# A two-layer gated cross-attention kernel: low halves in small pieces, more weight buffers, attention products of layer two in pairs, and new orders on every engine

### What does this kernel compute?

```python
x = x + tanh(g_xattn[0]) * xattn0(layernorm(x), ctx, wq, wk, wv, wo, wk_ctx, wv_ctx, q_norm_w, k_norm_w)
x = x + tanh(g_ffn[0])   * down(sparsify_2to4(silu(n @ w_gate) * (n @ w_up)))      # n = layernorm(x)
x = x + tanh(g_xattn[1]) * mha(layernorm(x), ctx, ctx)                             # no projections
x = x + tanh(g_ffn[1])   * bit_linear(gelu(bit_linear(layernorm(x), w1, b1)), w2, b2)
# xattn0: 16 query heads of 128, 4 key heads; keys and values from ctx and from n;
#   RMS norm over each head times a weight, then RoPE (own tokens only), scores/sqrt(128), causal softmax, @ wo
# mha: 16 heads of 32, causal with -10000, queries 256 x keys 256
# bit_linear: RMS norm, activations rounded to 8-bit steps, sign(w)*mean|w|, plus b
```

### What does the change do?

It rewrites 557 lines into 926. What it does:

- The first five weight pieces are loaded and split in two or four parts, and TensorE waits for parts. Low halves on GpSimd are made in four instructions of 128 x 512 for each piece, spread between its other work.
- Each table of the setup has its own semaphore in place of one for all; the weighted tables are made on GpSimd; the query cosines are no longer loaded twice.
- Both token blocks are projected together for each quarter of a piece. 30 products of constants run first, and more single products of unused result are put among the first attention units.
- Keys and queries are scaled by their inverse RMS while they are turned (eight products by head, VectorE), so the exponential takes the negated maximum as it is: the bias instruction of L1304 goes.
- Four more raw buffers for weights in the later part, and loading of them starts earlier.
- Layer two: scores and values of two units are made together, the products of the units alternating; four buffers for transposed probabilities, in place of two.
- The bias b1 of the first quantised product is added by a one-row product on TensorE, ahead of the product, in place of eight VectorE instructions of L1535; gelu reads PSUM and scales. Two of the eight squares go to VectorE; the filler products (keep_clock) of the tail are fewer.
- The order of every engine is written anew.

```diff
...
+EARLY = {"kc": 4, "vc": 2, "k": 2, "q0": 2, "v": 2}
+DVE, POOL = "dve", "pool"
+SHARED = {"kc": ((DVE, 1),) * 4, "vc": ((DVE, 2),) * 2, "k": ((DVE, 2),) * 2, "q0": ((DVE, 2),) * 2,
+          "v": ((DVE, 2), (POOL, 1), (POOL, 1))}
...
+RAW_LATE, RAW_A, RAW_B, RAW_C, RAW_D = 3, 4, 5, 6, 7
+RAW_OF = {"g2": RAW_LATE, "u2": RAW_D, "w10": RAW_A, "g3": RAW_B, "u3": RAW_C, "w11": RAW_LATE, "w12": 0, "d0": 2, "d1": RAW_B,
+          "w13": 1, "w20": RAW_LATE, "d2": 0, "d3": 2, "w21": 1, "w22": RAW_LATE, "w23": 2}
...
+    def second_part(eng, name, j):
+        e, width = shares(name)[j]
+        k = sum(n for _, n in shares(name)[:j])
+        own = slice(k, k + width)
+        await_first(eng, name, k + width - 1)
+        eng.tensor_tensor(lo_of(name)[:, own, :], raw4(name)[:, own, :], hi_of(name)[:, own, :].bitcast(F32),
+                          ALU.subtract).then_inc(w_second_pool if e == POOL else w_second_dve, 1)
...
+        def load_parts(name):
+            n, parts = position(name), EARLY[name]
+            to, before = raw_at(n), before_in_raw(n)
+            if before is not None:
+                sp.wait_ge(w_first, before + 1)
+                await_second(sp, ORDER[before])
+            for j in range(parts):
+                cols = slice(j * PIECE // parts, (j + 1) * PIECE // parts)
+                arrived = w_arrived[to] if j == parts - 1 else part_arrived[name, j]
+                sp.dma_start(raw[to][:, cols], io["weights"][n, :, cols]).then_inc(arrived, 16)
...
-        sp.dma_start(k_cos[:], io["c_cos_tok"]).then_inc(setup, 16)
-        sp.dma_start(k_sin[:], io["c_sin_tok"]).then_inc(setup, 16)
-        load_piece(2)
-        sp.dma_start(q_cos[:], io["c_cos_tok"]).then_inc(setup, 16)
-        sp.dma_start(q_sin[:], io["c_sin_tok"]).then_inc(setup, 16)
-        sp.dma_start(qw[:], io["L0_xattn_q_norm_w"].partition_broadcast(P)).then_inc(setup, 16)
-        sp.dma_start(by_sin[:, 0:P], io["c_diag_mask"]).then_inc(setup, 16)
-        sp.dma_start(gates[:, 0:2], io["g_xattn"].partition_broadcast(P)).then_inc(setup, 16)
-        sp.dma_start(gates[:, 2:4], io["g_ffn"].partition_broadcast(P)).then_inc(setup, 16)
-        sp.dma_start(later[:], io["c_later"]).then_inc(setup, 16)
-        for n in range(3, len(ORDER)):
+        sp.dma_start(kw[:], io["L0_xattn_k_norm_w"].partition_broadcast(P)).then_inc(kw_arrived, 16)
+        load_parts("k")
+        sp.dma_start(k_cos[:], io["c_cos_tok"]).then_inc(angles_arrived, 16)
+        sp.dma_start(k_sin[:], io["c_sin_tok"]).then_inc(angles_arrived, 16)
+        load_parts("q0")
+        sp.dma_start(qw[:], io["L0_xattn_q_norm_w"].partition_broadcast(P)).then_inc(qw_arrived, 16)
+        sp.dma_start(by_sin[:, 0:P], io["c_diag_mask"]).then_inc(mask_arrived, 16)
+        load_parts("v")
+        load_piece(5)
+        sp.dma_start(gates[:, 0:2], io["g_xattn"].partition_broadcast(P)).then_inc(gates_arrived, 16)
+        sp.dma_start(gates[:, 2:4], io["g_ffn"].partition_broadcast(P)).then_inc(gates_arrived, 16)
+        sp.dma_start(later[:], io["c_later"]).then_inc(later_arrived, 16)
...
 
-        for t in range(TT):
-            layer_norm(t)
+        def key_tables():
+            pool.wait_ge(angles_arrived, 2 * 16)
+            pool.wait_ge(kw_arrived, 16)
+            for angle, tab in ((k_cos, k_cos_w), (k_sin, k_sin_w)):
+                pool.tensor_tensor(tab, angle[:], kw[:].rearrange("p (a d) -> p a d", a=1).to_broadcast([P, TT, HD]),
+                                   ALU.mult).then_inc(key_tables_done, 1)
+        def query_tables():
+            pool.wait_ge(qw_arrived, 16)
...
         for u in range(UNITS):
-            if u in pieces_at:
-                second_of(pool, pieces_at[u])
-            for hd in range(GROUP):
-                norm(u, hd)
-            if u + 2 < UNITS:
-                queries(u + 2)
+            if u in pieces_at: second_part(pool, pieces_at[u], 0)
+            if 1 <= u and u + 1 < UNITS: add_queries(u + 1)
+            if u in pieces_at: second_part(pool, pieces_at[u], 1)
+            norm(u, 0)
+            if u in pieces_at: second_part(pool, pieces_at[u], 2)
+            norm(u, 1)
+            norm(u, 2)
...
+        def project_both(name, banks, full, k):
+            s_hi, s_lo = (ct_hi, ct_lo) if name in ("kc", "vc") else (nt_hi, nt_lo)
+            await_second(pe, name, k)
+            for i in range(TT):
+                t = slice(i * P, (i + 1) * P)
+                last = three_passes(pe, banks[i][:], [(s_hi[:, k, t], s_lo[:, k, t], hi_of(name)[:, k, :], lo_of(name)[:, k, :])],
                                     start=k == 0, stop=k == DC - 1)
-            last.then_inc(full, 1)
+                if k == DC - 1:
+                    last.then_inc(full, 1)
...
+        def warm_up():
+            pe.wait_ge(warm_set, 1)
+            for _ in range(30):
+                pe.matmul(Q[:], junk[:, 0, :], junk[:].rearrange("p h d -> p (h d)"), start=True, stop=True)
+        def keep_started():
+            pe.wait_ge(v_done, TT)
+            pe.wait_ge(kt_done, 2 * TT)
+            pe.matmul(Y[0][:], k_hi[:, 0, 0:P], k_hi[:, 0, :], start=True, stop=True)
...
+        warm_up()
+        context_keys(0)
+        context_keys(1)
+        context_keys(2)
+        context_keys(3)
+        tokens(0)
+        context_values(0)
+        tokens(1)
+        context_values(1)
+        context_values(2)
+        turn_keys(0)
+        context_values(3)
+        own_keys(0)
...
         for u in range(UNITS):
             prior, ahead = u >= 1, u + 2 < UNITS
+            if u == 0: keep_started()
             scores(u, 0)
             scores(u, 1)
-            if ahead:
-                project(u + 2, 0)
-            if prior:
-                turn_probs(u - 1, 0)
-                turn_probs(u - 1, 1)
-            if u >= 2:
-                sum_heads(u - 2, 0)
+            if u == 1: keep_started()
+            if u == 0: keep_started()
+            if u == 0: keep_started()
+            if u == 0: keep_started()
+            if prior: turn_probs(u - 1, 0)
+            if u == 1: keep_started()
+            if u >= 2: sum_heads(u - 2, 0)
+            if prior: turn_probs(u - 1, 1)
+            if u == 0: keep_started()
+            if u == 0: keep_started()
+            if u == 0: keep_started()
...
+        def scores1(pair):
+            t = 2 * pair // E1
+            keys, units1 = (t + 1) * P, (2 * pair, 2 * pair + 1)
             pe.wait_ge(qt_done, t + 1)
-            after(pe, exp1_done, 2 * (n - 2))
+            if pair == 0:
+                pe.wait_ge(unseen_set, 4)
+            after(pe, exp1_done, 2 * (2 * pair - 1))
             for i in range(2):
-                c = heads_of(e)[i] // 4
-                last = pe.matmul(S1[n % 3][:, i * L:i * L + keys], qt[t][rows, c, :], ctT[rows, c, 0:keys],
-                                 start=True, stop=True)
-            last.then_inc(S1_full, 1)
+                for n in units1:
+                    e = n % E1
+                    r, c = e % 4, heads_of(e)[i] // 4
+                    rows = slice(r * HD1, (r + 1) * HD1)
+                    last = pe.matmul(S1[n % 3][:, i * L:i * L + keys], qt[t][rows, c, :], ctT[rows, c, 0:keys],
+                                     start=True, stop=True)
...
+        def values1(pair):
+            t, units1 = 2 * pair // E1, (2 * pair, 2 * pair + 1)
+            pe.wait_ge(pt1_done, 2 * pair + 2)
+            if pair == 0:
+                pe.wait_ge(ctx_arrived, 16)
+            if 2 * pair == E1:
                 pe.wait_ge(sv_done, 1)
-            for i, hd in enumerate(heads_of(e)):
-                c, r = divmod(hd, 4)
+            for i in range(2):
                 for kb in range(t + 1):
-                    last = pe.matmul(O1[t][r * HD1:(r + 1) * HD1, c * P:(c + 1) * P], ctx[:, kb, hd * HD1:(hd + 1) * HD1],
-                                     pt1[n % 2][:, i, kb, :], start=kb == 0, stop=kb == t)
-            last.then_inc(PV1_done, 1)
+                    for n in units1:
+                        hd = heads_of(n % E1)[i]
+                        c, r = divmod(hd, 4)
+                        last = pe.matmul(O1[t][r * HD1:(r + 1) * HD1, c * P:(c + 1) * P], ctx[:, kb, hd * HD1:(hd + 1) * HD1],
+                                         pt1[n % 4][:, i, kb, :], start=kb == 0, stop=kb == t)
+                        if i == 1 and kb == t:
...
+        def turn_factors(t):
+            pe.wait_ge(per_done, t + 1)
+            if t == 1:
+                pe.wait_ge(exp1_done, 2 * 2 * E1)
+            pe.transpose(RQ[t], per_from_q[:, t:t + 1].to_broadcast([P, P]), ident[:]).then_inc(RQ_full, 1)
+        def add_bias(t, blocks_of_h):
+            pe.wait_ge(row_done, t + 1)
+            pe.wait_ge(late_arrived, 2 * 16)
+            if t == 0:
+                pe.wait_ge(*((gelu_done, 2) if blocks_of_h[0] == 2 else (xqt_done, 1)))
+            if t == 1:
+                pe.wait_ge(gelu_done, NS)
+            for n in blocks_of_h:
```

(249 more changed lines are left out.)

981 lines of the change are left out of this document (522 added, 459 removed).

### Where does the old version spend its time?

One profiled execution on the slowest core, in us unless ns is written; L12 is line 12 of the kernel. 1 busy time (PEld: TensorE's weight loads), 2 busy tenths in 40 slices (PEclk: granted clock), 3 DMA queues, 4 the chain that ended last, 5 costly groups with the idle time before them and its releaser, 6 DMA issues.

```text
span 351.8 us, 4024 instructions; the slowest of 8 cores (345.9 to 351.8 us)
## 1 busy us (share of the span) xinstructions
PE 284.0 (81%) x1364; PEld 208.2 (59%) x1364; DVE 228.7 (65%) x381; ACT 192.9 (55%) x403; POOL 133.0 (38%) x92
## 2 busy tenths in 40 slices
PE   0570997677999999975989699689987999998676
PEld 0450785455767777653667488467765765774232
DVE  1627996674754655557456639989878275645982
ACT  2346345335666656734542276084896766666670
POOL 0106627882848749555303253705050002021210
PEclk9995799968999999999899799969998999999999
DMA  6982730333031230230200648736990150000001
GB/s 144 271 274 124 240 120 1 119 119 121 0 119 47 75 119 11 110 119 10 112 0 0 227 133 251 234 114 178 305 335 20 60 149 3 0 2 0 0 2 60
DMA packets 8004, 38.07 MB, mean 108 GB/s; under 512 B 1072, under 2 KB 2736, under 8 KB 3888
## 3 DMA queue, kind: packets, MB, share of 16 engines
q1 hardware_dynamic: 7984, 37.82, 33.2%
HBM read 37.29 MB, written 0.52 MB: 107 GB/s over the span
## 4 chain that ended last, share of the span: by engine, by line
PE 42%; DVE 30%; ACT 9%; issue 7%; DMA 6%; SPq 4%; POOL 1%; POOLq 0%; ACTq 0%; DVEq 0%
PE bank L115 7%; PE bank L117 7%; PE bank L116 7%; DVE bias L1304 4%; PE bank L730 4%; PE bank L752 4%; DMA later<-in_c_later 3%; DVE nmax L1297 3%; ACT prob L973 3%; DMA raw_late<-in_weights 2%; PE bank L740 2%; PE bank L590 2%; DVE pt_lo L1314 2%; DVE sizes L343 2%; PE bank L600 2%
## 5 line engine op out<-in xcount | busy, mean ns | idle before, releaser
L346 POOL TENSOR_TENSOR w_lo<-raw,w_hi 128x2048 fp32r<-128x2048 f32 x17 | 78.0, 4592 | 46.8 <-ACT w_hi L905 46.8
L115 PE MATMUL bank<-w_hi,nt_hi 128*128 128x512 f32 x112 | 47.9, 428 | 6.6 <-DVE h L1378 4.5
L905 ACT ACTIVATE w_hi<-raw 128x2048 fp32r<-128x2048 f32 x23 | 44.1, 1919 | 12.1 <-DMA raw<-in_weights 11.0
L116 PE MATMUL bank<-w_hi,nt_lo 128*128 128x512 f32 x112 | 46.1, 412 | 0.0
L117 PE MATMUL bank<-w_lo,nt_hi 128*128 128x512 f32 x112 | 45.9, 410 | 0.0
L973 ACT ACTIVATE prob<-bank,bias,rq 128x384 f32<-128x384 f32 (+1 forms) x32 | 22.9, 720 | 38.2 <-DVE bias L1304 38.2
L1314 DVE TENSOR_TENSOR pt_lo<-bank,pt_hi 128x512 fp32r<-128x512 f32 x28 | 18.5, 686 | 21.7 <-ACT pt_hi L980 21.7
L441 POOL TENSOR_SCALAR prob<-prob,rsum 128x384 f32<-128x384 f32 (+1 forms) x32 | 20.1, 640 | 32.1 <-DVE rsum L1309 32.1
L115 PEld LDWEIGHTS bank<-w_hi,nt_hi 128*128 128x128 f32 x112 | 22.6, 202 | 11.6 <-issue 5.6
L115 PE MATMUL bank<-w_hi,ct_hi 128*128 128x512 f32 x16 | 8.4, 522 | 23.2 <-DVE w_lo L1223 12.4
L590 PE MATMUL bank<-k_hi,q_hi 128*128 128x384 f32 (+1 forms) x32 | 15.3, 479 | 13.0 <-ACT prob L973 7.2
(11 more groups left out here) (199 smaller groups left out, 716.7 us busy)
## 6 DMA issues: line engine op xcount, KB each, us to landing
raw<-in_weights SPq DMA_DIRECT2D x27, 1024.0 KB, 6.1
raw_late<-in_weights SPq DMA_DIRECT2D x4, 1024.0 KB, 8.3
raw<-in_weights SPq DMA_DIRECT2D x2, 512.0 KB, 9.0
b<-in_L_ffn_b SPq DMA_DIRECT2D x1, 1024.0 KB, 5.4
ctT<-in_ctxT SPq DMA_DIRECT2D x1, 512.0 KB, 3.7
x_even<-in_x SPq DMA_DIRECT2D x1, 512.0 KB, 10.3
ctx<-in_ctx SPq DMA_DIRECT2D x1, 512.0 KB, 3.7
out_rows<-x_even SPq DMA_DIRECT2D x2, 256.0 KB, 2.1
```

The lines of the kernel that those rows point to most:

```text
L115: pe.matmul(out, wh, xh, start=(start and k == 0), stop=False)
L116: pe.matmul(out, wl, xh, start=False, stop=False)
L346: eng.tensor_tensor(lo_of(name)[:], raw4(name), hi_of(name)[:].bitcast(F32), ALU.subtract).then_inc(done, 1)
L905: act.activation(hi_of(name)[:], raw4(name), ACT.Copy).then_inc(w_first, 1)
```

### How long did it take before?

| what | before |
|---|---|
| median of 3 runs (lowest, highest) | 353.7 us (352.47, 356.67) |
| profiled execution, slowest core: span | 351.8 us |
| spans of the eight cores | 345.9 to 351.8 us |
| busy: PE, DVE, ACT, POOL | 284.0, 228.7, 192.9, 133.0 us |
| share of the chain that ended last: PE, DVE, ACT, issue, DMA, SPq | 42%, 30%, 9%, 7%, 6%, 4% |
| its largest DVE line | bias L1304, 4% |
| low halves on POOL, L346, 128 x 2048 | 17, 4592 ns each |
| low halves on DVE, L346, 128 x 2048 | 6, 2615 ns each |

### Faster or slower?

New time over old: 0.8454, so faster.

The kernel after takes 298.86 us (median of 8 runs, 297.64 to 301.25) against 353.2 us before: ratio 0.8454, interval 0.842 to 0.8488, so 54 us or 15.5% faster. Two of the eight executions were in a slower state of the chip and are left out of the ratio.

The account below looks back on a forecast made before the run. TensorE, busy 284.0 of 351.8 us, was taken to wait at times in every stage for VectorE, itself waiting for things the change shortens. Gains 12 + 12 + 6 + 7 + 3 = 40 gave 314, set to 317 us, range 303 to 333.

Parts of the forecast that it names:

- five terms: Predicted gains by stage: start 12, attention of layer zero 12, feed-forward 6, layer two 7, tail 3 us; sum 40.
- Attention, 12 us forecast: Layer zero: with GpSimd cut in four and the bias off the chain, some 12 of TensorE's 20 us idle come back.
- The stall itself: Attention of layer zero: bias of 4.38 us beside a GpSimd low half of 4.58; quarters hold VectorE about 1.15 us each.
- Feed-forward part, 6 us forecast: Feed-forward part: the same stalls of VectorE behind GpSimd's low halves stand here; ending them gains 6 us.
- Start, 12 us forecast: Start: separate semaphores, parts and tables on GpSimd bring the first scores from about 62 to about 50 us.
- The VectorE product of 4.92 us: Start: chain hangs 4.92 us on one VectorE product, elsewhere under 1 us, while GpSimd makes a low half.
- Layer two, 7 us forecast: Layer two: overlapping products of two different rows, a unit loses up to half its score and value time; 7 us.
- tail, 3 and 3.0: Tail: adding the bias by products takes VectorE from the chain, 3 us.
- ScalarE would set the pace: Layer two: once products of two rows overlap, ScalarE, busy 29.67 of 45 us, limits the stage.
- The discount, 3 us: Whole kernel: some waits will reappear behind others, so 317 us was said in place of 314.

### Why was the prediction wrong?

The direction was right and the size was not: 317 us were forecast, with 303 as the lower bound, and 298.86 were measured. Of the five terms, those of the start, of layer two and of the tail came near; attention and the feed-forward part were each sized at about half.

**Main cause of the outcome.** Attention of layer zero gave 22.3 of the 55.3 us between the profiles, and its cause is the end of the 16 bias instructions of 128x2 (the negated maximum times the inverse RMS, on VectorE), on which the exponentials, and behind them TensorE, had to wait. With those left out alone, and nothing else of the change, the kernel before went from 355.0 to 332.69 us, and its attention from 127.5 to 106.2 us; the kernel after has 105.2. The new order, the fillers and the quarters are hardly needed to explain this stage, though the new order needs the quarters to reach it: with whole pieces on GpSimd the kernel after took 324.81 us, 26 more, and TensorE waited 12.0 us in attention for the sum of the turned queries, which then stands behind 4.6 us of other work on GpSimd. With no bias and with GpSimd's pieces in quarters, and nothing else of the change, the kernel before took 328.31 us, half of the way; the other 29 us or so are the new orders, parts, buffers, pairs and the tail's products, the start first (12 us).

**Attention, 12 us forecast, 22.3 measured: the step that failed.** The prediction took the 20 us in which TensorE was idle, expected 12 of them back, and left the 110 us of busy time alone. Between the two profiles 16.3 us of idle time and 6.0 of busy time went. Two things were missing. First, busy time is not fixed: without the bias the same 525 instructions of TensorE took 100.52 us in place of 108.09, as the granted clock of the stage went from 0.95 to 1.00. A stretch of the kernel before shows it, around a 4.4 us stall of the bias that begins at 75.66 us:

```profile
71.00:84.00 13.00, 9.96 (x30) 6.58 (x31) 9.52 (x12) 5.25 (x14) 8.23 (x6) 0.63 0.35 117
84.00:98.00 14.00, 13.38 (x76) 10.82 (x76) 8.58 (x19) 8.97 (x23) 9.74 (x8) 0.98 0.10 40
```

30 products took 9.96 us at a clock of 0.63, and then 76 took 13.38 at 0.98. Secondly, the bias was treated as a stall only. Made by two instructions of 128x1 with one tensor input, which never took over 217 ns, it still cost 10.8 us as a link (117.0 us of attention against 106.2 without it), because two maxima had to be there before the first exponential; up to 2.9 us of this are the second instruction's.

**The stall itself: right in kind.** The prediction read from a bias of 4.38 us beside a GpSimd piece of 4.58 us that VectorE stands still behind GpSimd. The same bias took from 160 to 4474 ns in the kernel before, and from 203 to 217 ns as an instruction with a single tensor. That each quarter would hold VectorE for about 1.15 us was nearly right: with quarters alone the longest bias took 1.28 to 1.31 us on seven cores, and 2.05 on one. What the quarters did not do is end the stalls: all sixteen biases took 10.7 us in place of 15.7, and attention gained 5.4 us by them. The page "SBUF — State Buffer" of the Trainium skill, section "Summary: rules for kernel authors", says that of a VectorE instruction with two SBUF inputs and a GpSimd instruction that reads SBUF the second to issue is blocked until the first finishes; the bias of two inputs agrees, as its 4.37 us from 75.66 end with GpSimd's piece, and the 2.05 us of the one core are longer than any single quarter. The stall is not a matter of two inputs alone: the normalisation of 128x512, with one tensor input, took 4.79 us beside a whole piece and 0.55 us elsewhere.

**Feed-forward part, 6 us forecast, 12.4 measured.** With quarters alone this stage fell by 5.5 us, and by 7.1 with quarters and no bias, which is the forecast term (the cores of one run differ here by up to 5 us, so the two are not apart). In it are the normalisation, 4.79 us before and 1.51 with quarters, and the two-to-four choice. The longest product of the choice went from 4.67 us to 1.38 with quarters (first before, then with quarters; min/median/max in ns):

```profile
L1405 DVE TENSOR_TENSOR score<-c x4: 283/285/4666, 222.0 to 265.3; 128x256 bf16<-128x256 bf16 x4
```

```profile
L1410 DVE TENSOR_TENSOR score<-c x4: 283/285/1378, 207.6 to 253.3; 128x256 bf16<-128x256 bf16 x4
```

The other 5 to 7 us come from what the prediction gave no price, the four more weight buffers and the new order; they were not told apart. TensorE's longest wait there, 4.5 us for VectorE's product of gate and up (5.0 with quarters alone), is gone only in the kernel after, and its busy time fell from 77.0 to 73.1 us.

**Start, 12 us forecast, 11.8 measured.** The wait for the last table of the setup (11.30 us on the chain) reached TensorE as a wait of 10.6 us for the low half of the normalised tokens (first line, before); the kernel after has only the two short waits below it (its fillers cover the wait for the first piece):

```profile
PE bank L115 <- DVE nt_lo L1209: 10.6, 1, 10.6
```

```profile
PE bank L133 <- DVE w_lo L402: 2.8, 2, 2.2
PE bank L766 <- DVE junk L1638: 1.4, 1, 1.4
```

The VectorE product of 4.92 us that the prediction named took 1.67 us with quarters alone, and the start was 2.6 us shorter. Without the 30 products of constants and the other fillers the first score product came at 48.1 us, no later than with them (49.2), so it was not the fillers. Semaphores, parts and order were not told apart.

**Layer two, 7 us forecast, 5.8 measured; tail, 3 and 3.0.** Products of two units run side by side: values of two units take 1.00 us where one unit took 0.99, and scores 1.06 where one took 1.05. With the two units' products issued one unit after the other, values took 1.46 us and the stage 35.1 to 35.3 us in place of 33.2 to 33.5 on the cores at full clock. So the alternation is worth 1.9 us; the other 3.9 are the scores of two units issued together, the buffers and the order, not told apart. That ScalarE would set the pace did not come out: it is busy for 25.2 of the 33.3 us, TensorE for 29.1. The tail was tested by no run of its own, so that its 3 us came as forecast says nothing of the cause.

**The discount, 3 us.** The sum of 40 us gave 314, and the forecast was set 3 us higher for waits that would reappear. In the measured stages no such loss showed.

### What carries over to other kernels?

Do not price a stall by the idle time of the engine that waits: look at the granted clock behind it as well, and at the count of products that a stretch finishes. A tiny product of two on-chip tensors on the critical chain is worth removing, or, where it is as narrow as 128x1, turning into a form with one tensor and a scalar, wherever GpSimd works with long instructions; count apart what it costs as a link between two engines. Cut GpSimd's long instructions, and put its short work that others await between the cuts.

### What did the runs show of the hardware that was not expected?

A VectorE product of 128x2 took 160 ns alone and up to 4474 ns beside a GpSimd subtraction of 4.6 us, while a maximum from PSUM (534 to 692 ns over its two widths) and a 128x1 multiplication by a scalar of each partition (203 to 217 ns) kept their times. A normalisation of 128x512 with one tensor input did not: 4785 ns beside such a subtraction, 546 elsewhere. With quarters back to back the longest product of 128x2 took 1.28 to 1.31 us on seven cores and 2.05 on one, and the median on that core rose to 425 ns from 162. Four quarters cost GpSimd 5.0 us back to back and 5.4 spread out, one whole piece 4.6. Score products on 32 rows of two units took 1.06 us together, alternating or not, while value products needed the alternation (1.00 against 1.46 us); why the two differ stays open.
